# Edge counts from one packed product, and a softmax with one exponential, in a two-block graph attention kernel

**Profile.** How to read it: one execution, slowest core, us unless ns; L and a number is a source line. 1 busy time by engine, 2 the same in 40 slices (tenths; PEclk the granted TensorE clock), 3 DMA queues, 4 the chain that set the end, 5 groups by cost and what they waited for, 6 DMA issues and landing times.

```text
span 371.1 us, 6198 instructions
## 1 busy us (share of the span) xinstructions
PE 355.4 (96%) x2104; PEld 304.1 (82%) x2104; DVE 219.4 (59%) x570; ACT 213.7 (58%) x373; POOL 247.6 (67%) x170
## 2 busy tenths in 40 slices
PE   7899979999999999999999999998988999999994
PEld 4788868888988988898898898897666788888883
DVE  3996766428328345543741923736776788763875
ACT  4996466756755664673765665565352667244601
POOL 2789619595866947849668595692268976397911
PEclk9999999999999999999999999999999999999999
DMA  7979936637637536754663752755073256436002
GB/s 250 320 244 262 389 128 197 224 95 250 178 96 257 184 134 180 241 172 126 215 239 98 251 174 91 241 188 204 0 219 134 90 165 193 165 94 242 8 0 85
DMA packets 24544, 65.15 MB, mean 176 GB/s; under 512 B 1952, under 2 KB 3024, under 8 KB 24528
## 3 DMA queue, kind: packets, MB, share of 16 engines
q1 hardware_dynamic: 20720, 55.19, 44.7%
q10 hardware_dynamic: 3808, 9.76, 8.8%
HBM read 64.15 MB, written 0.79 MB: 175 GB/s over the span
## 4 chain that ended last, share of the span: by engine, by line
PE 71%; ACT 7%; DVE 6%; issue 6%; POOL 5%; DMA 4%; SPq 0%; POOLq 0%; DVEq 0%; ACTq 0%
PE ps L918 52%; PE ps L1202 7%; PE ps L1003 6%; DMA raw<-in_L_gnn_W 4%; POOL ring_lo L364 3%; ACT ring_hi L351 2%; PE ps L982 1%; PE ps L1268 1%; PE ps L1036 1%; ACT rows_hc L689 1%; POOL ring_lo L380 1%; ACT z L689 1%; PE ps L968 1%; ACT am L689 1%; POOL x_sb L619 1%
## 5 line engine op out<-in xcount | busy, mean ns | idle before, releaser
L364 POOL TENSOR_TENSOR ring_lo<-raw,ring_hi 128x768 fp32r<-128x768 f32 x94 | 170.7, 1851 | 75.1 <-ACT ring_hi L351 75.0
L351 ACT ACTIVATE ring_hi<-raw 128x768 fp32r<-128x768 f32 x96 | 77.5, 851 | 35.2 <-PE ps L918 28.6
L380 POOL TENSOR_TENSOR ring_lo<-raw,ring_hi 128x512 fp32r<-128x512 f32 (+1 forms) x40 | 59.7, 1521 | 24.0 <-ACT ring_hi L373 23.9
L1402 DVE CUSTOM_DVE_ANT_0 e<-ps,att 128x768 f32<-128x768 f32 (+1 forms) x54 | 40.0, 796 | 51.3 <-PE ps L918 48.7
L918 PE MATMUL ps<-ring_hi,zT_hi 128*128 128x512 f32 (+1 forms) x256 | 69.4, 346 | 0.9 <-DVE zT_lo L1558 0.6
L918 PE MATMUL ps<-ring_lo,zT_hi 128*128 128x512 f32 (+1 forms) x256 | 67.4, 338 | 0.0
L918 PE MATMUL ps<-ring_hi,zT_lo 128*128 128x512 f32 (+1 forms) x256 | 67.2, 338 | 0.0
L918 PE MATMUL ps<-ring_hi,xT_hi 128*128 128x512 f32 x192 | 51.3, 343 | 2.3 <-POOL ring_lo L364 1.0
L918 PE MATMUL ps<-ring_lo,xT_hi 128*128 128x512 f32 x192 | 50.3, 339 | 0.0
L918 PE MATMUL ps<-ring_hi,xT_lo 128*128 128x512 f32 x192 | 50.2, 338 | 0.0
L918 PEld LDWEIGHTS ps<-ring_hi,zT_lo 128*128 128x128 f32 x256 | 43.2, 188 | 5.6
(11 more groups left out here) (163 smaller groups left out, 562.2 us busy)
## 6 DMA issues: line engine op xcount, KB each, us to landing
raw<-in_L_gnn_W SPq DMA_DIRECT2D x54, 768.0 KB, 4.4
raw<-in_L_gnn_Wr SPq DMA_DIRECT2D x8, 768.0 KB, 4.3
att<-in_L_gnn_a_src ACTq DMA_DIRECT2D x10, 384.0 KB, 4.6
att<-in_L_gnn_a_dst ACTq DMA_DIRECT2D x10, 384.0 KB, 5.4
raw<-in_L_gnn_W SPq DMA_DIRECT2D x4, 384.0 KB, 6.1
x_sb<-in_x SPq DMA_DIRECT2D x3, 256.0 KB, 5.7
rows_hc<-in_L_gnn_b SPq DMA_DIRECT2D x1, 512.0 KB, 6.3
rows_hc<-in_L_gnn_g SPq DMA_DIRECT2D x1, 512.0 KB, 7.2
```

Source lines behind the costliest of these rows:

```text
L351: eng.activation(slot_hi(c), raw_chunk(c), ACT.Copy).then_inc(hi_done, 1)
L364: eng.tensor_tensor(slot_lo(c), raw_chunk(c), slot_hi(c).bitcast(F32), ALU.subtract)\
L380: eng.tensor_tensor(ring_lo[:, q["ring_at"]:q["ring_at"] + w], raw[:, q["raw_group"], q["raw_at"]:q["raw_at"] + w], ring_hi[:, q["ring_at" ...
L1402: dve.tensor_tensor_reduce(junk[:, at:at + w], of[:, (k - first_head(a)) * w:(k - first_head(a) + 1) * w], att[:, half_at * row + k * w:ha ...
```

**Starting point.**

| | before |
|---|---|
| median of 3 runs | 373.37 us (373.24 to 375.03) |
| profiled execution, its own time | 373.22 us |
| its span in the trace | 371.1 us |
| PE busy | 355.4 us (96%), 2104 instructions |
| DVE busy | 219.4 us (59%), 570 instructions |
| ACT busy | 213.7 us (58%), 373 instructions |
| POOL busy | 247.6 us (67%), 170 instructions |
| granted PE clock | 0.998 of full speed |
| chain that ended last | PE 71%; ACT 7%; DVE 6%; issue 6%; POOL 5%; DMA 4% |

**Reference program.**

```python
def gat_conv(x, src, dst, W, a_src, a_dst, b, heads, out_ch):
    h = (x @ W).reshape(n, heads, out_ch)
    alpha_src = jnp.einsum('nhc,hc->nh', h, a_src)
    alpha_dst = jnp.einsum('nhc,hc->nh', h, a_dst)
    e = jax.nn.leaky_relu(alpha_src[src] + alpha_dst[dst], 0.2)
    m = jax.ops.segment_max(e, dst, num_segments=n)
    p = jnp.exp(e - m[dst])
    alpha = p / jax.ops.segment_sum(p, dst, num_segments=n)[dst]
    out = jax.ops.segment_sum(h[src] * alpha[:, :, None], dst, num_segments=n)
    return out.reshape(n, heads * out_ch) + b
# block 0: x = layernorm(x + gat_conv(elu(gat_conv(x, 8 heads)), 1 head))
# block 1: two more, with layer norms and x @ Wr residuals
```

**Patch.**

**Counts.** A destination of the lower 128 nodes gets weight -1, one of the upper 128 nodes weight 4096, in a one-hot of only 128 columns. A step (a sign, or a comparison with 0.5 taken off) 257 columns wide replaces the ramp, so 32 products replace 68. One difference gives the packed counts, and VectorE unpacks both tiles by rounding with a large constant; the loops are added from the identity matrix. Counts are made ahead of the first head's scores, which used to come a chunk later.

**Order.** The edges are loaded on SyncE's queue, VectorE makes the low parts of chunks 0 to 3 of the first phase rather than 0 and 1, the first head's features are rounded ahead of its dots, and the first accumulation starts from the high part alone.

**Softmax.** ScalarE makes a second copy of the scores, 0.2(s + d) by scale and bias, VectorE takes its maximum with s (both up to a part that is constant in a row), and one exponential follows.

```diff
-FIRST = 2
+FIRST = 4
...
+        ACT_STEPS = 20
+        STEPS_EARLY = 5
+        PACK = 4096.0
+        ROUND = 1.5 * 2.0 ** 36
...
-            def ramps(first, end):
+            def steps(first, end):
                 for t in range(first, end):
-                    bias = edges_f[:, 0, t:t + 1] if t < ET else self_f[:, t - ET:t - ET + 1]
-                    act.activation(ramp(t), iota[:, :], ACT.Relu, bias=bias).then_inc(ramp_act_done, 1)
+                    act.activation(step(t), iota[:, :], ACT.Sign, bias=src_bias[:, t:t + 1]).then_inc(step_act_done, 1)
...
+            def leaks(a):
+
+                act.wait_ge(scores_bc, a + 1)
+                for i in range(NT):
+                    act.wait_ge(a_dst_done, before(a) + heads_of(a) * (i + 1))
+                    for k in range(heads_of(a)):
+                        at = s_at(a, k)
+                        act.activation(e1[:, first_head(a) + k, i, :], ps[:, at:at + N], ACT.Identity,
+                                       bias=a_d[:, pair(a, k, i)], scale=SLOPE).then_inc(leak_done, 1)
+
             def exps(a, order):
 
-                act.wait_ge(bias_done, 2 * a + 2)
-                for i in order:
-                    for k in range(first_head(a), first_head(a) + heads_of(a)):
-                        c = 2 * k + i
-                        at = masked_at(a, k - first_head(a), i)
-                        act.activation(e1[:, k, i, :], at, ACT.Exp, bias=bias1[:, c:c + 1]).then_inc(e_done, 1)
-                        act.activation(at, at, ACT.Exp, bias=bias2[:, c:c + 1], scale=SLOPE).then_inc(e_done, 1)
+                for n, i in enumerate(order):
+                    act.wait_ge(masked, before(a) + heads_of(a) * (n + 1))
+                    for k in range(heads_of(a)):
+                        at = masked_at(a, k, i)
+                        act.activation(at, at, ACT.Exp, bias=top[:, pair(a, k, i)], scale=-1.0).then_inc(e_done, 1)
...
             for c in (0, 1):
                 split_hi(act, 1, c)
-            ramps(10, 17)
+            steps(10, 14)
+            projected_hi(0)
             for c in (2, 3):
                 split_hi(act, 1, c)
-            ramps(17, ACT_RAMPS)
+            steps(14, ACT_STEPS)
             for c in (4, 5):
                 split_hi(act, 1, c)
-            projected_hi(0)
+            leaks(0)
             att_for(1)
-
-            act.wait_ge(counted, NT)
-            act.activation(ramp_sum, ps[:, COUNT_AT[0]:COUNT_AT[0] + NT * N], ACT.Copy).then_inc(ramps_copied, 1)
-            for c in (0, 1, 2):
+            for c in (0, 1):
                 split_hi(act, 2, c)
+            act.wait_ge(counted, 1)
+            act.activation(step_sums, ps[:, STEPS_AT:STEPS_AT + 1 + N], ACT.Copy).then_inc(sums_copied, 1)
+            act.wait_ge(far_done, 1)
+            act.activation(counts[:, :, :].rearrange("p i n -> p (i n)"), ps[:, COUNT_AT:COUNT_AT + NT * N],
+                           ACT.Copy).then_inc(counts_done, 1)
             exps(0, (1, 0))
...
             for c in range(CH):
                 if c == 2:
                     pe.wait_ge(b1_ready, 2)
-                    count_edges(0, COUNT_HALF)
-                    count_loops()
-                    count_edges(COUNT_HALF, ET)
-                if c == 3:
+                    count_edges()
                     scores(0)
                 project_chunk(1, 1, c)
             weights(0)
...
+            pe.wait_ge(z_hi_done, 1)
+            for c in (0, 1):
+                chunk(2, c)
+                first_accumulate(c, 1, passes=FIRST_TWO)
             pe.wait_ge(z_lo_done, 1)
             clear_acc(0)
...
+            for c in (0, 1):
+                first_accumulate(c, 1, passes=LAST_ONE)
+                first_accumulate(c, 0).then_inc(chunk_used, 1)
...
             def hots(first, end):
                 for t in range(first, end):
-                    dve.tensor_scalar(hot(t, 1), iota_ps, edges_f[:, 1, t:t + 1], None, ALU.is_equal)\
+                    dve.tensor_scalar(hot(t), iota_ps[:, 1:1 + P], row_of[:, t:t + 1], weight_of[:, t:t + 1], ALU.is_equal, ALU.mult)\
                        .then_inc(hot_done, 1)
...
+            dve.scalar_tensor_tensor(packed, step_sums[:, 0:N], -1.0, ps[:, STEPS_AT + 1:STEPS_AT + 1 + N],
+                                     ALU.mult, ALU.add).then_inc(packed_done, 1)
+            dve.wait_ge(packed_done, 1)
+            dve.tensor_scalar(in_upper, packed, PACK - 1.5, ROUND, ALU.add, ALU.add).then_inc(rounded, 1)
+            dve.wait_ge(rounded, 1)
+            dve.tensor_scalar(in_upper, in_upper, ROUND, 0.0, ALU.subtract, ALU.max).then_inc(unpacked, 1)
+            dve.wait_ge(unpacked, 1)
+            dve.tensor_tensor(in_lower, in_upper, packed, ALU.subtract).then_inc(unpacked, 1)
...
             def softmax(h):
-                masked_scores(h)
-                projected_lo(h)
+                leaky_scores(h)
+                dve.wait_ge(leaky_done, 2 * h + 2)
+                projected_lo(h, 0)
+                for i in (1, 0):
+                    tile_tops(h, i)
+                projected_lo(h, 1)
                 normalised(h)
                 weights_lo(h)
```

More of the change, by code:

```diff
@@ L138, in build_gnn @@
         zeros = sb("zeros", [P, BANK], BF16)
-        iota = sb("iota", [P, N], BF16)
+        iota = sb("iota", [P, 1 + N], BF16)
         edges = sb("edges", [P, 2, ET], I32)
         edges_f = sb("edges_f", [P, 2, ET])
-        self_i = sb("self_i", [P, NT], I32)
-        self_f = sb("self_f", [P, NT])
+        src_bias = sb("src_bias", [P, ET])
+        upper = sb("upper", [P, ET])
+        row_of = sb("row_of", [P, ET])
+        weight_of = sb("weight_of", [P, ET])
         raw = sb("raw", [P, RG, 2 * D])
@@ L188, in build_gnn, with hot, step @@
         per_home = ET // len(hot_homes)
[L190 to L202, removed]
+        def hot(t):
+            at = (t % per_home) * 2 * N
+            return hot_homes[t // per_home][:, at:at + P]
+        def step(t):
+            at = (t % per_home) * 2 * N + P
+            return hot_homes[t // per_home][:, at:at + 1 + N]
+        iota_i = hs[:, 0:1 + N].bitcast(I32)
+        step_sums = hs[:, 2 * N:3 * N + 1]
+        packed = hs[:, 4 * N:5 * N]
         ps = ctx.enter_context(nc.psum_tensor("ps", [P, 8 * BANK], F32))
@@ L246, in build_gnn @@
         iota_cast = sem("iota_cast")
[L247 to L250, removed]
+        src_biased = sem("src_biased")
+        edges_split = sem("edges_split")
         hot_done = sem("hot_done")
-        ramp_act_done = sem("ramp_act_done")
-        ramp_dve_done = sem("ramp_dve_done")
+        step_act_done = sem("step_act_done")
+        step_dve_done = sem("step_dve_done")
         counted = sem("counted")
-        ramps_copied = sem("ramps_copied")
-        bends_done = sem("bends_done")
-        edge_counts_done = sem("edge_counts_done")
+        sums_copied = sem("sums_copied")
+        packed_done = sem("packed_done")
+        rounded = sem("rounded")
+        unpacked = sem("unpacked")
+        loops_added = sem("loops_added")
         counts_done = sem("counts_done")
@@ L531, in load_phase @@
                 for g in range(RG):
-                    sp.wait_ge(lo_by["pool"], POOL_CH * p - POOL_CH + 2 * (g + 1) - FIRST)
+                    if isinstance(p, int) and p == 1 and 2 * (g + 1) <= FIRST:
+                        sp.wait_ge(lo_by["dve"], 2 * (g + 1))
+                    else:
+                        sp.wait_ge(lo_by["pool"], POOL_CH * p - POOL_CH + 2 * (g + 1) - FIRST)
                     load(p, g, view(g))
@@ L711, in _ @@
             act.dma_start(rows_d[:, 3, :], b0_b2.partition_broadcast(P)).then_inc(b2_loaded, 16)
-            ramps(4, 10)
+            steps(5, 10)
             def projected_hi(h):
-                act.wait_ge(a_dst_done, 2 * h + 2)
+                if isinstance(h, int) and h == 0:
+                    act.wait_ge(chunk_used, CH)
+                else:
+                    act.wait_ge(a_dst_done, 2 * h + 2)
                 for i in range(NT):
@@ L759, in weights_tiles_hi, with elu @@
                     act.activation(*weights_tile(a, pT_hi, i), ACT.Copy).then_inc(wt_hi_done, 1)
-            def elu(h, hi_first=False):
+            def elu(h):
                 for q in range(3):
-                    if q == 1 and hi_first:
-                        elu_hi(h, 0)
                     act.wait_ge(agg_done, 3 * h + q + 1)
@@ L771, in elu @@
                                        bias=b1_minus[:, bass.ds(KD * h + t, 1)], scale=-1.0).then_inc(elu_relu, 1)
-                    if q == 2 or q == 1 and not hi_first:
+                    if q > 0:
                         elu_hi(h, q - 1)
@@ L792, in softmax_and_elu @@
             def softmax_and_elu(h, last=False):
+                leaks(h)
                 projected_hi(h)
@@ L850, in _ @@
             chunks_hi(0, 2)
-            act.wait_ge(a_dst_done, before(A_CONV2) + 2)
+            leaks(A_CONV2)
             projected_tile_hi(A_CONV2, 1)
```

(122 more changed lines are left out.)

134 lines of the change are left out of this document (49 added, 85 removed).

**Estimate beforehand.** TensorE, busy for 355.4 of 371.1 us, was taken to set the time. Counting's 3.3 us was only partly kept because of VectorE's chain; 373.4 less 2.3 gave 371.1 us, range 369.0 to 373.3.

**Outcome.** New time over old: 0.9849, so faster.

| | before | after |
|---|---|---|
| median | 374.2 us (4 runs, 373.24 to 375.13) | 368.27 us (4 runs, 367.73 to 368.49) |
| ratio, 95% interval | | 0.9849 (0.9816 to 0.9881) |
| profiled execution | 373.22 us | 368.3 us |
| its span | 371.1 us | 366.5 us |

What follows compares the result with a forecast made beforehand.

Steps and rivals of the forecast that it cites:

- TensorE's counting is on its path: Counting ahead of the first head: thirty-two products instead of 64 and four end it about 3.7 us earlier.
- The first phase loses 0.4 us of it: First phase: VectorE's two extra chunks and edge arithmetic, while TensorE waits, cost some 0.4 us, leaving 3.3 us.
- VectorE's chain is barely earlier: First head: sums not copied much before 33.5 us, normalised weights at about 40 us, 1.5 us earlier.
- The ELU starts 2.5 us earlier: First ELU, which started at 47.27 us: about 2.5 us earlier, with three remaining dots ahead of it instead of four.
- Filling TensorE's gap doesn't pay: Behind the first ELU: accumulating from the high part fills a TensorE gap, but the next scores need the whole ELU.
- The second head's softmax gives back 0.3 us: Second head: its softmax, with ScalarE's leaks first, may give back 0.3 us.
- The loop and the later softmaxes are even: Steady loop: chain ends within 0.1 us of before, so the loop neither gains nor loses; later softmaxes about even.
- the way to be slower that I named: Six loop heads: leaky scores wait for ScalarE, use up 0.8 us of slack, cost 0.5 us each; 374 us; slower: 0.07.

**Why the prediction had the direction and missed the size.**

The forecast was 371.1 us, 2.3 us faster, with a range from 369.0 to 373.3 us. Measured were 368.27 us, below the range, and a span 4.6 us shorter.

The main cause of the gain is the halved counting on TensorE, which became 3.6 us shorter (7.13 us to 3.54 us). With 31 counting products added back TensorE reached the third head's scores 3.53 us later, of the 4.57 us by which the old kernel was later there (both counted from the start of counting), and the median rose from 368.27 to 372.59 us. The shorter softmax behind it is what lets the gain through. With the old softmax alone put back the loss was 1.26 us at that mark (median 370.43 us), and with both put back 2.96 us (median 370.9 us), less than with the extra products alone. Read the other way, starting from both put back, the shorter counting alone would gain 1.7 us there, the new softmax alone would lose 0.6 us, since its score copies hold up the unpacking, and the two together gain 3.0 us. (The medians, which scatter more, order them alike: 0.5 us won, 1.7 us lost and 2.6 us won.) The old kernel had 66 products where the doubled counting has 63, which is another 0.2 us. The rest, 1.4 us, is as much as the stretch from the first head's weights to the second head's scores became shorter (12.76 us to 11.33 us) by the new order of work there: 0.7 us from one dot moved into a wait (with it put back, TensorE was 0.68 us later at the second head's scores) and 0.8 us from ScalarE's order in the first ELU, which is read from the traces and was not tested.

- **TensorE's counting is on its path, 3.7 us less.** Right: 3.59 us. (That the size fits so well is partly luck: I took 68 old products at 0.115 us each and an end of counting at 33.5 us, where it was 66 at 0.108 us and TensorE started its next work at 33.19 us.)
- **The first phase loses 0.4 us of it, because VectorE rounds two more chunks.** Wrong in sign. Counting began 0.36 us earlier and ended 3.95 us earlier, where I had 3.3. Two waits for GpSimd's low parts, 0.18 and 0.81 us, were gone, and a wait of 0.57 us for the bias rows had come. With the two chunks given back to GpSimd counting began at 25.64 us against 25.70 us, so it isn't who rounds them but the order around them.
- **VectorE's chain is barely earlier: the sums are copied at 33.5 us and the weights are done at about 40 us.** This is the step that failed most. The weights were done at 38.65 us, 2.8 us earlier instead of 1.5. The copy of the sums started at 32.07 us and ended at 32.44 us, 1.1 us ahead of my 33.5, and 0.65 us of that is the earlier end of counting, on which this copy hangs: with 3.4 us more of counting the scores, the score copies, the copy of the sums and TensorE's pick-up all moved by 3.4 us. The unpacking and the softmax behind it took 3.1 us each where my sum has 3.2 and 3.3.
- **The ELU starts 2.5 us earlier.** It started 3.8 us earlier: 2.8 us from the weights, 0.7 us from the one dot that now runs while VectorE waits for the rounded weights, and 0.3 us because TensorE takes the weights 0.05 us behind their end and not 0.4 us.
- **Filling TensorE's gap doesn't pay, because the next scores wait for the whole ELU.** Right: without the fill the span was 366.4 us against 366.5 us. But the ELU itself became 0.8 us shorter, by ScalarE's order in it: before, VectorE waited 0.70 us inside it. The prediction put that at nothing.
- **The second head's softmax gives back 0.3 us.** It gave back 0.6 us, as a wait of 0.66 us for the weights. With the old softmax that wait was not there.
- **What else the forecast left out.** The second head's ELU had stood behind a chunk whose load landed late (ScalarE waited 2.49 us), which cost TensorE 0.79 us. After the change the wait is gone, and that is most of a step of 0.9 us of lead. It comes from the softmax: the wait is there in all three traces with the old softmax (2.09 to 2.49 us) and in none with the new one, even with the counting made as long as before. The likely reason, not tested by itself, is that the weight load is now asked for ahead of the attention rows and wanted later behind its own request.
- **The loop and the later softmaxes are even.** Nearly. The loop has no wait in either kernel, and the way to be slower that I named did not happen; but the weights are there 0.5 us ahead where they were 0.8 us ahead, 0.2 us later behind the scores than before, where I had allowed 0.1. The lead grows by 0.43 us from the third head to the eighth: heads take 30.32 us after and 30.41 us before, and the softmax isn't the reason, since heads take 30.33 us with the old one. That cause is open. From there to the end the lead shrinks by 0.76 us, and 0.33 us of it is the new softmax in block 1: between the scores of the last two of its four heads and the next transposes TensorE took 19.49 us with it and 19.16 us without (19.06 us before). The rest is open.

What failed, then, was the end of the first head's weights (1.5 us earlier forecast, 2.8 measured), from it the start of the first ELU (2.5 forecast, 3.8 measured), and two terms that I had put at nothing, the shorter ELU (0.8 us) and the late load (0.8 us). That counting sits on TensorE's path and that VectorE's chain behind it limits the gain was right.

**What to carry to other kernels.**

When two engines reach a meeting point almost together, as TensorE and VectorE did at 41.9 and 41.5 us here, shortening one side pays only as far as the other follows. Two changes can then need each other: here the shorter counting gains 1.7 us without the new softmax, the new softmax loses 0.6 us without the shorter counting, and both together gain 3.0 us. Price both sides from the same starting mark, and ask what that mark itself waits for. A copy that an in-order engine queues behind another result inherits that result's wait; here the sums were ready at 29.2 us and were copied at 32.07 us. Filling a wait with work pays nothing when a later wait on the same path ends at a fixed time, while moving an operation into a wait of the engine that sets the time does. And a wait that vanished is put down to a cause only when a run with that cause taken back brings it back: the late load looked like a matter of being earlier, and went with the softmax.

**What the hardware showed that I had not expected.**

Halving the width of VectorE's one-hots, from 256 columns to 128, saved it little. Rows of 256 columns read from PSUM, with one per-partition operand and one operation, started 0.39 us apart (24.60 and 24.99 us before); rows of 128 columns with two operands and two operations started 0.32 us apart (15.08 to 25.25 us for 32). The steps of 257 bf16 columns, from SBUF to SBUF, started 0.20 to 0.21 us apart, though they are twice as wide. Source views of the kernel after:

```profile
L1371 DVE TENSOR_SCALAR rows_hc<-ps,row_of,weight_of x16: 432/436/456, 20.2 to 24.9; 128x128 bf16<-128x128 f32 x16
```

```profile
L1389 DVE TENSOR_SCALAR rows_hc<-iota,edges_f x12: 285/290/296, 9.2 to 13.2; 128x257 bf16<-128x257 bf16 x12
```

By the Trainium skill, "VectorE: DVE Perf Modes", section "The perf-mode tier table", a `tensor_scalar` on bf16 in SBUF can run in a 4x mode and one that touches PSUM in at most 2x. The order of the two durations agrees, 0.29 us for 257 columns and 0.43 us for 128, but these runs don't separate where the input lies from its type or from the second operand.
